# Two normalising stages of a graph network: scales by chunk of rows, scaling on ScalarE, loops overlaid

## The chip, the cores and the metric

One core of one Trainium2 chip runs the whole program. The metric is the device time of one execution in microseconds (us), the median of several runs.

## The reference

A graph with 12,500 nodes of 256 features and 200,000 edges passes an attention layer and a diffusion layer, and each result is added to its input and normalised over the 256 features:

```python
def _layernorm(x, axis=-1, eps=1e-05):
    m = jnp.mean(x, axis=axis, keepdims=True)
    v = jnp.var(x, axis=axis, keepdims=True)
    return (x - m) / jnp.sqrt(v + eps)

# attention: 16 heads; segment softmax over the edges of a node
    out = jax.ops.segment_sum((v[t] * attn[..., None]).reshape(e, DIM), s, num_segments=n)
# diffusion: 4 numbers ("stalk") a node
    x_stalk = x @ W_r + b_r
    diff = x_stalk[dst] - x_stalk[src]
    out = jnp.zeros_like(x_stalk).at[dst].add(diff).at[src].add(-diff)
    out = jax.nn.gelu(out @ W_o + b_o, approximate=False)
# the whole
    x = _layernorm(x + attention(x))
    x = _layernorm(x + diffusion(x))
```

## The kernel before

The program runs as a row of stages, each closed before the next begins: counting and sorting the edges, attention (`attend`), the first normalising stage (`finish_attention`, tiles named settle), diffusion (`diffuse`), and the last stage (`finish`). All node rows stay in SBUF in `sums`, 98 blocks of 128 rows with 256 features and 16 softmax denominators; the normalising stages walk them in 14 chunks of 7 blocks. `finish_attention` first takes the reciprocal of all denominators in one operation, then VectorE divides each chunk, adds the chunk of `x` that a DMA brought, and takes its statistics; when all 14 chunks are through, means and scales of all rows are worked out in one go. Only then does a second loop centre and scale each chunk on VectorE, while TensorE transposes it and multiplies it by `W_r`, and ScalarE copies the transposes and writes the normalised rows back; one DMA stores all stalks at the end. `finish` has the same form: a loop that expands the flow with `W_o` on TensorE, takes Gelu on ScalarE, adds it and takes statistics on VectorE; then the scales of all rows; then a loop in which VectorE centres and scales a chunk into one of two buffers and a DMA stores it. The loops are hardware loops with two chunks a turn.

Of the kernel before, what the change touches and what calls it, by code (L numbers as in the profile page):

```python
# [15 lines left out]
ACT = mybir.ActivationFunctionType  # L16
# [1155 lines left out]
def chunk_rows(sums, g):  # L1172
    return sums[:, bass.ds(g * CHUNK, CHUNK), 0:DIM]


def move_chunks(engine, move):

    move(0, 0, 0, CHUNK, P)
    move(0, 1, CHUNK, CHUNK, P)
    with engine.Fori(1, HALF - 1) as i:  # L1180
        for h in range(2):
            move(i, h, (2 * i + h) * CHUNK, CHUNK, P)
    move(HALF - 1, 0, (CHUNKS - 2) * CHUNK, CHUNK, P)
    move(HALF - 1, 1, (CHUNKS - 1) * CHUNK, WHOLE, P)
    move(HALF - 1, 1, NB - 1, 1, NLAST)


class Norm:

    def __init__(self, nc, k):  # L1190
        self.nc = nc
        self.all_stats = k.sb("all_stats", [P, NB, 6])
        self.mean = k.sb("mean", [P, NB])
        self.scale = k.sb("scale", [P, NB])
        self.gap = k.sb("gap", [P, NB])
        self.between = k.sb("between", [P, NB])
        self.within = k.sb("within", [P, NB])
        self.normal = k.sb("normal", [P, 2, CHUNK, DIM])
        self.rows_ready = k.sem("rows_ready")
        self.stats_ready = k.sem("stats_ready")  # L1200
        self.step = k.sem("step")
        self.guarded = k.sem("guarded")
        self.rooted = k.sem("rooted")
        self.centred = k.sem("centred")
        self.normalised = k.sem("normalised")

    def take(self, sums, g):

        for j in range(CHUNK):
            self.nc.vector.bn_stats(self.all_stats[:, bass.ds(g * CHUNK + j, 1), :].rearrange("p a w -> p (a w)"),  # L1210
                                    sums[:, bass.ds(g * CHUNK + j, 1), 0:DIM].rearrange("p a n -> p (a n)")).then_inc(self.stats_ready, 1)

    def combine(self, dve):

        n = [0]

        def then(ins):
            n[0] += 1
            ins.then_inc(self.step, 1)
            dve.wait_ge(self.step, n[0])  # L1220
        v = self.nc.vector
        m0, m1 = self.all_stats[:, :, 1], self.all_stats[:, :, 4]
        s0, s1 = self.all_stats[:, :, 2], self.all_stats[:, :, 5]
        dve.wait_ge(self.stats_ready, NB)
        then(v.tensor_tensor(self.mean[:, :], m0, m1, ALU.add))
        then(v.tensor_scalar(self.mean[:, :], self.mean[:, :], 0.5, None, ALU.mult))
        then(v.tensor_tensor(self.gap[:, :], m0, m1, ALU.subtract))
        then(v.tensor_scalar(self.gap[:, :], self.gap[:, :], 0.5, None, ALU.mult))
        then(v.tensor_tensor(self.between[:, :], self.gap[:, :], self.gap[:, :], ALU.mult))
        then(v.tensor_tensor(self.within[:, :], s0, s1, ALU.add))  # L1230
        then(v.tensor_scalar(self.within[:, :], self.within[:, :], 1.0 / DIM, NORM_EPS, ALU.mult, ALU.add))
        v.tensor_tensor(self.within[:, :], self.within[:, :], self.between[:, :], ALU.add).then_inc(self.guarded, 1)
        dve.wait_ge(self.rooted, 1)
        then(v.reciprocal(self.scale[:, :], self.between[:, :]))

    def root(self, act):
        act.wait_ge(self.guarded, 1)
        self.nc.scalar.activation(self.between[:, :], self.within[:, :], ACT.Sqrt).then_inc(self.rooted, 1)

    def apply(self, dve, sums, g, h):  # L1240

        v = self.nc.vector
        v.tensor_tensor(self.normal[:, h], chunk_rows(sums, g), spread(self.mean[:, bass.ds(g * CHUNK, CHUNK)], DIM), ALU.subtract).then_inc(self.centred, 1)  # L1243
        dve.wait_ge(self.centred, g + 1)
        v.tensor_tensor(self.normal[:, h], self.normal[:, h], spread(self.scale[:, bass.ds(g * CHUNK, CHUNK)], DIM), ALU.mult).then_inc(self.normalised, 1)  # L1245


def finish_attention(nc, k, c, x, sums, W_r, b_r, stalk, stalks_dram):
# [14 lines left out]
    kept = k.sem("kept")  # L1263
# [5 lines left out]
    with nc.Block() as block:  # L1269
        @block.sync  # L1270
        def _(sp):
            sp.dma_start(weight[:, :, :], W_r.rearrange("(a p) n -> p a n", p=P)).then_inc(weights_in, 16)
            sp.dma_start(bias[:, :], b_r.rearrange("(a n) -> a n", a=1).to_broadcast([P, STALK])).then_inc(weights_in, 16)

            def load(i, h, b, blocks, rows):

                need(sp, norm.rows_ready, 2 * i + h - 1)
                sp.dma_start(xs[0:rows, h, 0:blocks, :] if blocks > 1 else xs[0:rows, h, CHUNK - 1:CHUNK, :],
                             x[bass.ds(b * P, blocks * rows), :].rearrange("(j p) n -> p j n", p=rows)).then_inc(x_in[h], 16)
            move_chunks(sp, load)  # L1280

            sp.wait_ge(stalk_ready, CHUNKS)
            sp.dma_start(stalks_dram.rearrange("(b p) s -> p b s", p=P), stalk[:, :, :]).then_inc(stalks_out, 16)
            sp.wait_ge(stalks_out, 16)
            sp.wait_ge(weights_in, 32)

        @block.vector
        def _(dve):
            nc.vector.tensor_scalar(inverse[:, :, :], sums[:, :, DIM:], SOFT_EPS, None, ALU.add).then_inc(den_step, 1)
            dve.wait_ge(den_step, 1)  # L1290
            nc.vector.reciprocal(inverse[:, :, :], inverse[:, :, :]).then_inc(den_step, 1)
            dve.wait_ge(den_step, 2)

            def mix(i, last):
                for h in range(2):
                    g = 2 * i + h
                    values = chunk_rows(sums, g).rearrange("p b (h d) -> p b h d", h=H)

                    need(dve, norm.rows_ready, g)
                    nc.vector.tensor_tensor(values, values, inverse[:, bass.ds(g * CHUNK, CHUNK), :].unsqueeze(3).to_broadcast([P, CHUNK, H, DV]), ALU.mult).then_inc(mixed, 1)  # L1300
                    if not (isinstance(g, int) and g == 0):
                        norm.take(sums, g - 1)
                    dve.wait_ge(mixed, g + 1)

                    dve.wait_ge(x_in[h], 16 * i + (32 if last and h == 1 else 16))
                    nc.vector.tensor_tensor(chunk_rows(sums, g), chunk_rows(sums, g), xs[:, h], ALU.add).then_inc(norm.rows_ready, 1)
            rounds_ahead(dve, HALF, mix)
            dve.wait_ge(norm.rows_ready, CHUNKS)
            norm.take(sums, CHUNKS - 1)
            norm.combine(dve)  # L1310
            dve.wait_ge(weights_in, 32)

            def add_bias(g, h):
                dve.wait_ge(stalked, g + 1)
                nc.vector.tensor_tensor(stalk[:, bass.ds(g * CHUNK, CHUNK), :], stalk_ps[h][:, 0:CHUNK * STALK].rearrange("p (j s) -> p j s", s=STALK),
                                        over(bias[:, :], CHUNK), ALU.add).then_inc(stalk_ready, 1)

            def normalise(i):
                for h in range(2):
                    g = 2 * i + h  # L1320

                    need(dve, turned, 4 * (g - 1))
                    need(dve, kept, g - 1)
                    norm.apply(dve, sums, g, h)
                    if not (isinstance(g, int) and g == 0):
                        add_bias(g - 1, 1 - h)
            rounds(dve, HALF, normalise)
            add_bias(CHUNKS - 1, 1)

        @block.scalar  # L1330
        def _(act):
            norm.root(act)

            def body(i):
                for h in range(2):
                    g = 2 * i + h

                    need(act, stalked, g - 1)
                    for u, (j, n) in enumerate(PAIRS):
                        act.wait_ge(turned, 4 * g + u + 1)  # L1340
                        nc.scalar.activation(normalT[:, h, j:j + n], normalT_ps[u][:, 0:n], ACT.Copy).then_inc(turned_copied, 1)
                    act.wait_ge(norm.normalised, g + 1)
                    nc.scalar.activation(chunk_rows(sums, g), norm.normal[:, h], ACT.Copy).then_inc(kept, 1)
            rounds(act, HALF, body)
            act.wait_ge(kept, CHUNKS)

        @block.tensor
        def _(pe):
            pe.wait_ge(weights_in, 32)

            def body(i):
                for h in range(2):
                    g = 2 * i + h
                    pe.wait_ge(norm.normalised, g + 1)
                    for u, (j, n) in enumerate(PAIRS):

                        need(pe, turned_copied, 4 * (g - 1) + u + 1)
                        for t in range(n):
                            for a in range(2):
# [414 lines left out]
```

## Time and profile before

| what | us |
|---|---|
| median of 3 runs | 7914.18 (7902.74 to 7915.47) |
| the profiled execution, own time / its span | 7906.29 / 7904.6 |
| first VectorE instruction of the first normalising stage | 5310.0 |
| first instructions of diffusion | 5561.4 |
| first VectorE instruction of the last stage | 7757.9 |
| the store of a chunk of output, issue to landing | 4.1 |
| the load of a chunk of x, issue to landing | 5.0 |

Positions are from the start of the span. Over the whole span PE is busy 83%, VectorE (DVE) 72%, ScalarE (ACT) 53%, GpSimd (POOL) 63%; the two stages of the change make up 251 and 147 us of it. A busy share of the whole says little about them, so stretches of the trace are read one by one. PEclk is the granted clock of TensorE, as a share of full speed.

### The profile page before, as it was taken

The page shows a single profiled execution, that of the slowest core. Times are in us where ns is not written, and L with a number is a line of the kernel's source. Part 1 is how long each engine was busy: PE and PEld are TensorE (multiplying, and loading weights), DVE is VectorE, ACT ScalarE, POOL GpSimd, SP SyncE. Part 2 cuts the span into 40 slices and gives each one's busy share as a digit, 9 for nine tenths or more (in the row PEclk, how much of TensorE's full clock was granted, in tenths as well). Part 3 has the DMA queues.
Part 4 walks back from the last instruction along what each step waited for, and adds up shares of the span by engine and source line. Part 5 has one row for each costly group of instructions (what it writes and reads, how often), then busy time and mean ns, then how long its engine had stood idle before and what let it go on. Part 6 is the DMA issues. An engine that isn't in the chain of part 4 may idle for free. (4 is left out here: it accounts for less than half of the span.)

```text
span 7904.6 us, 190542 instructions
## 1 busy us (share of the span) xinstructions
PE 6554.7 (83%) x42474; PEld 4849.9 (61%) x42475; DVE 5696.0 (72%) x21099; ACT 4209.5 (53%) x12397; POOL 4949.0 (63%) x4940
## 2 busy tenths in 40 slices
PE   8877777777776999999999999975688888888884
PEld 6655555556555777777777777765344444444443
DVE  6777777777776888888888888876455555555557
ACT  0133333333334666666666666632677777777773
POOL 0177777777774666666666666630677777777771
PEclk9987877787877999999999999985788888888887
DMA  4011111111114556555556655561200100011012
GB/s 146 12 39 37 39 37 39 37 39 37 39 36 128 164 166 168 163 167 163 163 164 168 168 163 167 164 121 47 15 14 14 14 14 14 14 14 14 14 14 67
DMA packets 653240, 633.14 MB, mean 80 GB/s; under 512 B 186600, under 2 KB 568143, under 8 KB 653008
## 3 DMA queue, kind: packets, MB, share of 16 engines
q0 software_dynamic: 211328, 358.86, 19.0%
q1 hardware_dynamic: 413456, 246.43, 11.3%
q10 hardware_dynamic: 28224, 25.70, 1.0%
q14 instruction: 201, 1.65, 0.1%
q8 instruction: 31, 0.51, 0.0%
HBM read 540.28 MB, written 90.16 MB: 80 GB/s over the span
## 5 line engine op out<-in xcount | busy, mean ns | idle before, releaser
L799 POOL DMA_INDIRECT attend_kv<-kv_dram,attend_rec x1680 | 1736.1, 1033 | 1152.3 <-PE attend_sum_ps L1082 642.7
L1448 POOL DMA_INDIRECT diffuse_far<-stalks_dram,diffuse_rec x1680 | 1668.3, 993 | 804.7 <-issue 510.1
L591 POOL DMA_INDIRECT records_dram<-sort_rec,sort_row x1564 | 1540.1, 985 | 524.2 <-issue 468.9
L1561 PE MATMUL diffuse_flow_ps<-diffuse_placed,diffuse_dst_hot 128*128 128x392 f32 x3360 | 1650.6, 607 | 223.0 <-DVE diffuse_placed L1524 222.2
L1082 PE MATMUL attend_sum_ps<-attend_kv,attend_hot 128*128 128x272 f32 x3360 | 1129.6, 422 | 109.0 <-DVE attend_kv L932 93.8
L576 ACT ACTIVATE sort_table<-sort_table_ps 128x98 f32<-128x98 f32 x1568 | 399.6, 255 | 1309.7 <-PE sort_table_ps L535 1225.7
L1524 DVE SCALAR_TENSOR_TENSOR diffuse_placed<-all_row,diffuse_of,diffuse_differs 128x392 f32<-128x392 f32 x1680 | 1006.0, 619 | 0.1
L499 PE MATMUL sort_other_ps<-all_ident,sort_src_f 128*128 128x128 f32 x1568 | 578.8, 369 | 463.9 <-DVE sort_junk_r L458 453.0
L953 DVE TENSOR_TENSOR all_sums<-all_sums,attend_sum_ps 128x272 f32 x1680 | 722.8, 430 | 248.5 <-PE attend_sum_ps L1082 240.0
L538 PE MATMUL sort_first_ps<-sort_table,sort_hot_pT 128*128 128x98 f32 x3136 | 861.5, 365 | 0.0
L1561 PEld LDWEIGHTS diffuse_flow_ps<-diffuse_placed,diffuse_dst_hot 128*128 128x128 f32 x3360 | 573.0, 214 | 246.3 <-DVE diffuse_placed L1524 221.7
L538 PEld LDWEIGHTS sort_first_ps<-sort_table,sort_hot_pT 128*128 128x128 f32 x3136 | 627.7, 248 | 109.5 <-issue 25.0
L499 PEld LDWEIGHTS sort_other_ps<-all_ident,sort_src_f 128*128 128x128 f32 x1568 | 263.0, 168 | 635.2 <-DVE sort_junk_r L458 600.7
L1082 PEld LDWEIGHTS attend_sum_ps<-attend_kv,attend_hot 128*128 128x128 f32 x3360 | 522.9, 196 | 166.7 <-issue 103.5
L820 ACT ACTIVATE attend_hot<-all_row,attend_rec 128x128 f32<-128x128 f32 x1680 | 534.0, 390 | 129.4 <-PE attend_sum_ps L1082 129.4
L1075 PE MATMUL attend_qk_ps<-attend_q,attend_hotT 128*128 128x128 f32 x3360 | 600.6, 275 | 0.0
L458 DVE SCALAR_TENSOR_TENSOR sort_junk_r<-sort_other_ps,sort_src_f,sorting_after 128x128 bf16<-128x128 f32 x1568 | 541.4, 345 | 65.2 <-PE sort_other_ps L499 46.8
L932 DVE TENSOR_TENSOR attend_kv<-attend_kv 128x512 f32<-128x512 f32 x840 | 569.5, 678 | 0.0
L1570 PEld LDWEIGHTS diffuse_near_ps<-diffuse_stalk_parts,diffuse_hotT 128*128 128x128 bf16 x1680 | 191.9, 114 | 599.2 <-issue 550.4
L1075 PEld LDWEIGHTS attend_qk_ps<-attend_q,attend_hotT 128*128 128x128 f32 x3360 | 517.4, 194 | 68.3 <-issue 1.2
L1505 DVE TENSOR_TENSOR diffuse_differs<-diffuse_far,diffuse_near 128x32 f32<-128x32 f32 x210 | 41.2, 196 | 714.5 <-DMA diffuse_far<-stalks_dram,diffuse_rec 714.5
L1074 PE MATMUL attend_qk_ps<-attend_rpe,attend_recT 114*128 114x256 bf16 x1680 | 465.6, 277 | 91.6 <-ACT attend_hotT L828 90.0
(238 smaller groups left out, 14555.6 us busy)
## 6 DMA issues: line engine op xcount, KB each, us to landing
attend_q<-queries_dram SPq DMA_DIRECT2D x1680, 64.0 KB
attend_kv<-kv_dram,attend_rec POOLq DMA_INDIRECT x1680
diffuse_far<-stalks_dram,diffuse_rec POOLq DMA_INDIRECT x1680
records_dram<-count_blank SPq DMA_DIRECT2D x30, 868.0 KB, 18.7
attend_rec<-records_dram SPq DMA_DIRECT2D x210, 124.0 KB
diffuse_rec<-records_dram SPq DMA_DIRECT2D x210, 124.0 KB
records_dram<-sort_rec,sort_row POOLq DMA_INDIRECT x1564
kv_dram<-sort_kv ACTq DMA_DIRECT2D x98, 192.0 KB
```

The lines of the kernel that those rows point to most:

```text
L458: nc.vector.scalar_tensor_tensor(junk_r[:, j], other_ps[j % 2][:, :], src_f[:, h, j:j + 1], c["after"][:, :], ALU.is_equal, ALU.mult, accu ...
L499: nc.tensor.transpose(other_ps[j % 2][:, :], src_f[:, h, j:j + 1].to_broadcast([P, P]), c["ident"][:, :]).then_inc(turned, 1)
L538: nc.tensor.matmul(first_ps[j % 2][:, :], hot_pT[:, j % 2], table[:, j % 2], start=True, stop=True).then_inc(looked_up, 1)
L591: nc.gpsimd.indirect_dma_start(rec_dram[:, :], bass.IndirectOffsetOnAxis(ap=row[0:parts, h, j:j + 1], axis=0), rec[0:parts, h, j], None).t ...
L799: nc.gpsimd.indirect_dma_start(kv[:, turn.slot, t, 0:DH + DIM], None, kv_dram[:, :], bass.IndirectOffsetOnAxis(ap=rec[:, turn.slot, t, DST ...
L932: nc.vector.tensor_tensor(values, values, pair[:, :, DH + DIM:].unsqueeze(3).to_broadcast([P, 2, H, DV]), ALU.mult).then_inc(weighted, 1)
L953: nc.vector.tensor_tensor(into, into, sum_ps[t % 2][:, 0:SUM], ALU.add).then_inc(tile_added, 1)
L1075: last = nc.tensor.matmul(qk_ps[u % 2][:, w, 0:DH], hotT[:, turn.slot, t], q[:, t], start=False, stop=True)
L1082: nc.tensor.matmul(sum_ps[t % 2][:, 0:SUM], hot[:, s.slot, t], kv[:, s.slot, t, DH:], start=True, stop=True).then_inc(tile_summed, 1)
L1448: nc.gpsimd.indirect_dma_start(far[:, turn.slot, t], None, stalks_dram[:, :], bass.IndirectOffsetOnAxis(ap=rec[:, turn.slot, t, DST:DST + ...
L1524: nc.vector.scalar_tensor_tensor(placed[:, t], spread(c["row"][:, 0:NB], STALK), of[:, turn.slot, t:t + 1], over(differs[:, turn.slot, t], ...
L1561: nc.tensor.matmul(flow_ps[:, :, :], dst_hot[:, turn.slot, t], placed[:, t], start=False, stop=False).then_inc(tile_into, 1)
```

## The change

- Mean and variance of a block come from `bn_aggr`, one instruction for each block, in place of eight operations over all 98 blocks; guard, root, reciprocal and shift (-mean x scale) are worked out for one chunk (in the last stage the root for batches of 5, 5 and 4 chunks).
- Centring and scaling are one ScalarE activation for each block (Identity with scale and bias by row), in place in `sums`. The two VectorE operations for each chunk, the buffer `normal` and the copy back are gone; stores and transposes read `sums`.
- In the first stage the reciprocals of the denominators are taken by chunk, and the two loops become one: VectorE works on chunk g while chunk g-1 is measured, g-2 gets its scales, g-3 or so is scaled, and g-5 gets its bias. TensorE transposes a chunk ahead of the products of the one before. Stalks are stored by chunk (all loads of x are issued ahead of these stores on the same queue).
- In the last stage all flows are copied into place in one operation ahead of the loop, TensorE and ScalarE turn the flow of a chunk ahead, and ScalarE scales chunks 0 to 6 within the loop, the rest after it.
- Hardware loops are gone in both stages; the code is written out.

The diff, with the lines that it removes left out (they stand above):

```diff
@@ -1170,79 +1170,72 @@
 def chunk_rows(sums, g):
...
+    return sums[:, g * CHUNK:(g + 1) * CHUNK, 0:DIM]
+def move_chunks(move):
+    for g in range(CHUNKS - 1):
+        move(g, 0, CHUNK, P)
+    move(CHUNKS - 1, 0, WHOLE, P)
+    move(CHUNKS - 1, WHOLE, 1, NLAST)
 class Norm:
     def __init__(self, nc, k):
         self.nc = nc
         self.all_stats = k.sb("all_stats", [P, NB, 6])
...
+        self.moments = k.sb("moments", [P, NB, 2])
+        self.guarded_var = k.sb("guarded_var", [P, NB])
+        self.deviation = k.sb("deviation", [P, NB])
         self.scale = k.sb("scale", [P, NB])
...
+        self.shift = k.sb("shift", [P, NB])
         self.rows_ready = k.sem("rows_ready")
         self.stats_ready = k.sem("stats_ready")
...
+        self.merged = k.sem("merged")
         self.guarded = k.sem("guarded")
         self.rooted = k.sem("rooted")
...
+        self.inverted = k.sem("inverted")
+        self.scales_ready = k.sem("scales_ready")
         self.normalised = k.sem("normalised")
...
+    def take(self, dve, sums, g):
+        dve.wait_ge(self.rows_ready, g + 1)
+        for b in range(g * CHUNK, (g + 1) * CHUNK):
+            self.nc.vector.bn_stats(self.all_stats[:, b, :], sums[:, b, 0:DIM]).then_inc(self.stats_ready, 1)
+    def merge(self, dve, g):
+        dve.wait_ge(self.stats_ready, CHUNK * (g + 1))
+        for b in range(g * CHUNK, (g + 1) * CHUNK):
+            self.nc.vector.bn_aggr(self.moments[:, b, :], self.all_stats[:, b, :]).then_inc(self.merged, 1)
+    def guard(self, dve, g):
+        mine = slice(g * CHUNK, (g + 1) * CHUNK)
+        dve.wait_ge(self.merged, CHUNK * (g + 1))
+        self.nc.vector.tensor_scalar(self.guarded_var[:, mine], self.moments[:, mine, 1], NORM_EPS, None, ALU.add).then_inc(self.guarded, 1)
+    def root(self, act, first, last):
+        mine = slice(first * CHUNK, last * CHUNK)
+        act.wait_ge(self.guarded, last)
+        self.nc.scalar.activation(self.deviation[:, mine], self.guarded_var[:, mine], ACT.Sqrt).then_inc(self.rooted, last - first)
+    def invert(self, dve, g):
+        mine = slice(g * CHUNK, (g + 1) * CHUNK)
+        dve.wait_ge(self.rooted, g + 1)
+        self.nc.vector.reciprocal(self.scale[:, mine], self.deviation[:, mine]).then_inc(self.inverted, 1)
+    def centre(self, dve, g):
+        mine = slice(g * CHUNK, (g + 1) * CHUNK)
+        dve.wait_ge(self.inverted, g + 1)
+        self.nc.vector.scalar_tensor_tensor(self.shift[:, mine], self.moments[:, mine, 0], -1.0, self.scale[:, mine], ALU.mult, ALU.mult).then_inc(self.scales_ready, 1)
+    def apply(self, act, sums, g):
+        act.wait_ge(self.scales_ready, g + 1)
+        for b in range(g * CHUNK, (g + 1) * CHUNK):
+            self.nc.scalar.activation(sums[:, b, 0:DIM], sums[:, b, 0:DIM], ACT.Identity, bias=self.shift[:, b:b + 1], scale=self.scale[:, b:b + 1]).then_inc(self.normalised, 1)
 def finish_attention(nc, k, c, x, sums, W_r, b_r, stalk, stalks_dram):
@@ -1260,7 +1253,6 @@
     x_in = [k.sem(f"x_in{h}") for h in range(2)]
     den_step = k.sem("den_step")
     mixed = k.sem("mixed")
...
     turned = k.sem("turned")
     turned_copied = k.sem("turned_copied")
     stalked = k.sem("stalked")
@@ -1272,102 +1264,105 @@
             sp.dma_start(weight[:, :, :], W_r.rearrange("(a p) n -> p a n", p=P)).then_inc(weights_in, 16)
             sp.dma_start(bias[:, :], b_r.rearrange("(a n) -> a n", a=1).to_broadcast([P, STALK])).then_inc(weights_in, 16)
...
+            def load(g, j, blocks, rows):
+                need(sp, norm.rows_ready, g - 1)
+                b = g * CHUNK + j
+                sp.dma_start(xs[0:rows, g % 2, j:j + blocks, :], x[b * P:b * P + blocks * rows, :].rearrange("(j p) n -> p j n", p=rows)).then_inc(x_in[g % 2], 16)
+            move_chunks(load)
+            for g in range(CHUNKS):
+                sp.wait_ge(stalk_ready, g + 1)
+                sp.dma_start(stalks_dram[g * CHUNK * P:(g + 1) * CHUNK * P, :].rearrange("(b p) s -> p b s", p=P),
+                             stalk[:, g * CHUNK:(g + 1) * CHUNK, :]).then_inc(stalks_out, 16)
+            sp.wait_ge(stalks_out, 16 * CHUNKS)
             sp.wait_ge(weights_in, 32)
         @block.vector
         def _(dve):
             nc.vector.tensor_scalar(inverse[:, :, :], sums[:, :, DIM:], SOFT_EPS, None, ALU.add).then_inc(den_step, 1)
             dve.wait_ge(den_step, 1)
...
+            def invert_sums(g):
+                mine = inverse[:, g * CHUNK:(g + 1) * CHUNK, :]
+                nc.vector.reciprocal(mine, mine).then_inc(den_step, 1)
+            def divide(g):
+                dve.wait_ge(den_step, g + 2)
+                values = chunk_rows(sums, g).rearrange("p b (h d) -> p b h d", h=H)
+                nc.vector.tensor_tensor(values, values, inverse[:, g * CHUNK:(g + 1) * CHUNK, :].unsqueeze(3).to_broadcast([P, CHUNK, H, DV]), ALU.mult).then_inc(mixed, 1)
+            def add_x(g):
+                dve.wait_ge(mixed, g + 1)
+                dve.wait_ge(x_in[g % 2], 16 * (g // 2 + 1) + (16 if g == CHUNKS - 1 else 0))
+                nc.vector.tensor_tensor(chunk_rows(sums, g), chunk_rows(sums, g), xs[:, g % 2], ALU.add).then_inc(norm.rows_ready, 1)
+            def add_bias(g):
                 dve.wait_ge(stalked, g + 1)
...
+                nc.vector.tensor_tensor(stalk[:, g * CHUNK:(g + 1) * CHUNK, :], stalk_ps[g % 2][:, 0:CHUNK * STALK].rearrange("p (j s) -> p j s", s=STALK),
                                         over(bias[:, :], CHUNK), ALU.add).then_inc(stalk_ready, 1)
...
+            invert_sums(0)
+            for g in range(CHUNKS + 5):
+                if g + 1 < CHUNKS:
+                    invert_sums(g + 1)
+                if 0 <= g - 2 < CHUNKS:
+                    norm.invert(dve, g - 2)
+                if g < CHUNKS:
+                    divide(g)
+                if 0 <= g - 2 < CHUNKS:
+                    norm.centre(dve, g - 2)
+                if 0 <= g - 1 < CHUNKS:
+                    norm.take(dve, sums, g - 1)
+                if g < CHUNKS:
+                    add_x(g)
+                if 0 <= g - 1 < CHUNKS:
+                    norm.merge(dve, g - 1)
+                    norm.guard(dve, g - 1)
+                if g == 4:
+                    dve.wait_ge(weights_in, 32)
+                if 0 <= g - 5 < CHUNKS:
+                    add_bias(g - 5)
         @block.scalar
         def _(act):
...
+            def copy_turned(g):
+                need(act, stalked, g - 1)
+                for u, (j, n) in enumerate(PAIRS):
+                    act.wait_ge(turned, 4 * g + u + 1)
+                    nc.scalar.activation(normalT[:, g % 2, j:j + n], normalT_ps[u][:, 0:n], ACT.Copy).then_inc(turned_copied, 1)
+            for g in range(CHUNKS + 2):
+                if g < CHUNKS:
+                    norm.root(act, g, g + 1)
+                if 0 <= g - 1 < CHUNKS:
+                    norm.apply(act, sums, g - 1)
+                if g >= 2:
+                    copy_turned(g - 2)
         @block.tensor
         def _(pe):
             pe.wait_ge(weights_in, 32)
...
+            def turn(g):
+                for u, (j, n) in enumerate(PAIRS):
+                    pe.wait_ge(norm.normalised, CHUNK * g + j + n)
+                    need(pe, turned_copied, 4 * (g - 1) + u + 1)
+                    for t in range(n):
+                        for a in range(2):
+                            last = nc.tensor.transpose(normalT_ps[u][:, t, a * P:(a + 1) * P], sums[:, g * CHUNK + j + t, a * P:(a + 1) * P], c["ident"][:, :])
+                    last.then_inc(turned, 1)
+            def make_stalks(g):
+                need(pe, stalk_ready, g - 1)
+                for u, (j, n) in enumerate(PAIRS):
+                    pe.wait_ge(turned_copied, 4 * g + u + 1)
+                    for t in range(j, j + n):
+                        for a in range(2):
+                            last = nc.tensor.matmul(stalk_ps[g % 2][:, t * STALK:(t + 1) * STALK], normalT[:, g % 2, t, a * P:(a + 1) * P], weight[:, a], start=(a == 0), stop=(a == 1))
+                last.then_inc(stalked, 1)
+            for g in range(CHUNKS + 1):
+                if g < CHUNKS:
+                    turn(g)
+                if g:
+                    make_stalks(g - 1)
 def diffuse(nc, k, c, stalk, stalks_dram, rec_dram, packed, flow):
@@ -1598,36 +1593,35 @@
     norm = Norm(nc, k)
     weight = k.sb("weight", [P, CHUNK, DIM])
...
+    flows = k.sb("flows", [P, CHUNKS, P])
+    flow_at = flows[:, :, 0:CHUNK * WITH_ONE].rearrange("p g (j s) -> p g j s", s=WITH_ONE)
     flowT = k.sb("flowT", [P, 2, P])
     bent = k.sb("bent", [P, 2, CHUNK, DIM])
     PAIRS = [(0, 2), (2, 2), (4, 2), (6, 1)]
+    BATCHES = [(0, 5), (5, 10), (10, CHUNKS)]
     flowT_ps = [k.ps(f"flowT_ps{h}", [P, P]) for h in range(2)]
     wide_ps = [k.ps(f"wide_ps{u}", [P, 2, DIM]) for u in range(4)]
     cleared = k.sem("cleared")
     weights_in = k.sem("weights_in")
...
     turned = k.sem("turned")
     turned_copied = k.sem("turned_copied")
     widened = k.sem("widened")
     bent_ready = k.sem("bent_ready")
...
+    rows_out = k.sem("rows_out")
     with nc.Block() as block:
         @block.sync
         def _(sp):
...
+            sp.wait_ge(cleared, 1)
             for j in range(CHUNK):
                 sp.dma_start(weight[j * WITH_ONE:j * WITH_ONE + STALK, j, :], W_o).then_inc(weights_in, 16)
                 sp.dma_start(weight[j * WITH_ONE + STALK:(j + 1) * WITH_ONE, j, :], b_o.rearrange("(a n) -> a n", a=1)).then_inc(weights_in, 16)
...
+            def store(g, j, blocks, rows):
+                sp.wait_ge(norm.normalised, CHUNK * g + j + blocks)
+                b = g * CHUNK + j
+                sp.dma_start(out[b * P:b * P + blocks * rows, :].rearrange("(j p) n -> p j n", p=rows), sums[0:rows, b:b + blocks, 0:DIM]).then_inc(rows_out, 16)
+            move_chunks(store)
+            sp.wait_ge(rows_out, 16 * (CHUNKS + 1))
             sp.wait_ge(weights_in, 32 * CHUNK)
         @block.vector
@@ -1636,73 +1630,82 @@
             nc.vector.memset(flows[:, :, :], 0.0).then_inc(cleared, 1)
             dve.wait_ge(cleared, 2)
             nc.vector.memset(flow_at[:, :, :, STALK:], 1.0).then_inc(cleared, 1)
...
+            nc.vector.tensor_scalar(flow_at[:, :, :, 0:STALK], flow.rearrange("p (g j) s -> p g j s", j=CHUNK), 1.0, None, ALU.mult).then_inc(cleared, 1)
+            def add_bent(g):
+                dve.wait_ge(bent_ready, 4 * (g + 1))
+                nc.vector.tensor_tensor(chunk_rows(sums, g), chunk_rows(sums, g), bent[:, g % 2], ALU.add).then_inc(norm.rows_ready, 1)
+            for g in range(CHUNKS):
+                add_bent(g)
+                if g:
+                    norm.take(dve, sums, g - 1)
+                    norm.merge(dve, g - 1)
+                    norm.guard(dve, g - 1)
+                for first, last in BATCHES:
+                    if g == last + 1:
+                        for done in range(first, last):
+                            norm.invert(dve, done)
+                        for done in range(first, last):
+                            norm.centre(dve, done)
+            norm.take(dve, sums, CHUNKS - 1)
+            norm.merge(dve, CHUNKS - 1)
+            norm.guard(dve, CHUNKS - 1)
+            first, last = BATCHES[-1]
+            for done in range(first, last):
+                norm.invert(dve, done)
+            for done in range(first, last):
+                norm.centre(dve, done)
         @block.scalar
         def _(act):
...
+            def copy_turned(g):
+                act.wait_ge(turned, g + 1)
+                need(act, widened, 4 * (g - 1))
+                nc.scalar.activation(flowT[:, g % 2], flowT_ps[g % 2][:, :], ACT.Copy).then_inc(turned_copied, 1)
+            def bend(g):
+                need(act, norm.rows_ready, g - 1)
+                for u, (j, n) in enumerate(PAIRS):
+                    act.wait_ge(widened, 4 * g + u + 1)
+                    nc.scalar.activation(bent[:, g % 2, j:j + n], wide_ps[u][:, 0:n], ACT.Gelu).then_inc(bent_ready, 1)
+            copy_turned(0)
+            scaled = 0
+            for g in range(CHUNKS):
+                if g + 1 < CHUNKS:
+                    copy_turned(g + 1)
+                bend(g)
+                for first, last in BATCHES:
+                    if g == last:
+                        norm.root(act, first, last)
+                if g >= BATCHES[0][1] + 2:
+                    norm.apply(act, sums, scaled)
+                    scaled += 1
+            first, last = BATCHES[-1]
+            norm.root(act, first, last)
+            for done in range(scaled, CHUNKS):
+                norm.apply(act, sums, done)
         @block.tensor
         def _(pe):
+            pe.wait_ge(cleared, 4)
             pe.wait_ge(weights_in, 32 * CHUNK)
...
+            def turn(g):
+                need(pe, turned_copied, g - 1)
+                nc.tensor.transpose(flowT_ps[g % 2][:, :], flows[:, g], c["ident"][:, :]).then_inc(turned, 1)
+            def widen(g):
+                pe.wait_ge(turned_copied, g + 1)
+                for u, (j, n) in enumerate(PAIRS):
+                    need(pe, bent_ready, 4 * (g - 1) + u + 1)
+                    for t in range(n):
+                        last = nc.tensor.matmul(wide_ps[u][:, t], flowT[:, g % 2], weight[:, j + t], start=True, stop=True)
+                    last.then_inc(widened, 1)
+            turn(0)
+            for g in range(CHUNKS):
+                if g + 1 < CHUNKS:
+                    turn(g + 1)
+                widen(g)
 def graph_network(nc, x, src, dst, edge_attr, Wqkv, bqkv, Wk_rpe, bk_rpe, Wq_rpe, bq_rpe, W_r, b_r, W_o, b_o, out, scratch):
```

## Rows read from the trace of the kernel before

**Rows 1.** Groups by shape: count | busy us, mean ns | idle before

```profile
L1291 DVE RECIPROCAL settle_inverse<-settle_inverse 128x1568 f32<-128x1568 f32 x1 | 10.0, 9953 | 0.0
...
L1684 ACT ACTIVATE finish_bent<-finish_wide_ps 128x256 f32<-128x256 f32 x14 | 5.3, 378 | 0.0
```

**Rows 2.** Busy time by stretch; header row, then the four loops

```profile
core 0: us, PE busy (x) PEld busy (x) DVE busy (x) ACT busy (x) POOL busy (x), PEclk, DMA share, GB/s
...
5321.00:5411.00 90.00, 0.00 (x0) 0.00 (x0) 87.24 (x126) 0.00 (x0) 0.00 (x0) 0.50 0.39 122
...
5416.00:5520.00 104.00, 100.86 (x553) 100.89 (x554) 57.95 (x41) 47.64 (x66) 0.00 (x0) 0.58 0.00 0
...
7772.00:7840.00 68.00, 46.18 (x194) 35.17 (x194) 65.07 (x134) 31.65 (x67) 0.00 (x0) 0.94 0.00 0
7840.00:7905.00 65.00, 0.00 (x0) 0.00 (x0) 56.03 (x28) 0.00 (x0) 0.00 (x0) 0.50 0.57 197
```

**Rows 3.** Timeline, end of the first stage: start us, us, engine, line

```profile
5527.90 0.40 SPq L1283 DMA_DIRECT2D stalks_dram<-all_stalk  x1
...
5561.48 0.17 DVE L1486 MEMSET diffuse_zero_mat<- 128x128 f32 x1 [33.61 <-PEq L1269]
```

More of the change, by code:

```diff
@@ L1172, in chunk_rows @@
 def chunk_rows(sums, g):
[L1173 to L1185, printed above, removed]
+    return sums[:, g * CHUNK:(g + 1) * CHUNK, 0:DIM]
[4 more added lines that the diff above has]
+    move(CHUNKS - 1, WHOLE, 1, NLAST)
 class Norm:
@@ L1213, in combine @@
[L1213 to L1245, printed above, removed]
+    def take(self, dve, sums, g):
+        dve.wait_ge(self.rows_ready, g + 1)
+        for b in range(g * CHUNK, (g + 1) * CHUNK):
+            self.nc.vector.bn_stats(self.all_stats[:, b, :], sums[:, b, 0:DIM]).then_inc(self.stats_ready, 1)
@@ L1273, in _ @@
             sp.dma_start(bias[:, :], b_r.rearrange("(a n) -> a n", a=1).to_broadcast([P, STALK])).then_inc(weights_in, 16)
[L1275 to L1284, printed above, removed]
+            def load(g, j, blocks, rows):
[8 more added lines that the diff above has]
+            sp.wait_ge(stalks_out, 16 * CHUNKS)
             sp.wait_ge(weights_in, 32)
@@ L1290, in _ @@
             dve.wait_ge(den_step, 1)
[L1291 to L1306, printed above, removed]
@@ L1316, in add_bias @@
                                         over(bias[:, :], CHUNK), ALU.add).then_inc(stalk_ready, 1)
[L1318 to L1328, printed above, removed]
+            invert_sums(0)
@@ L1330, in _ @@
         @block.scalar
         def _(act):
[L1332 to L1343, printed above, removed]
@@ L1349, in _ @@
             pe.wait_ge(weights_in, 32)
[L1351 to L1359, printed above, removed]
-                                last = nc.tensor.transpose(normalT_ps[u][:, t, a * P:(a + 1) * P], norm.normal[:, h, j + t, a * P:(a + 1) * P], c["ident"][:, :])
-                        last.then_inc(turned, 1)
-                    need(pe, stalk_ready, g - 1)
-                    for u, (j, n) in enumerate(PAIRS):
-                        pe.wait_ge(turned_copied, 4 * g + u + 1)
-                        for t in range(j, j + n):
-                            for a in range(2):
-                                last = nc.tensor.matmul(stalk_ps[h][:, t * STALK:(t + 1) * STALK], normalT[:, h, t, a * P:(a + 1) * P], weight[:, a], start=(a == 0), stop=(a == 1))
-                    last.then_inc(stalked, 1)
@@ L1609, in finish @@
     weights_in = k.sem("weights_in")
-    flow_copied = k.sem("flow_copied")
     turned = k.sem("turned")
@@ L1614, in finish @@
     bent_ready = k.sem("bent_ready")
-    rows_out = [k.sem(f"rows_out{h}") for h in range(2)]
+    rows_out = k.sem("rows_out")
     with nc.Block() as block:
@@ L1622, in _ @@
                 sp.dma_start(weight[j * WITH_ONE + STALK:(j + 1) * WITH_ONE, j, :], b_o.rearrange("(a n) -> a n", a=1)).then_inc(weights_in, 16)
-            def store(i, h, b, blocks, rows):
-                sp.wait_ge(norm.normalised, 2 * i + h + 1)
-                sp.dma_start(out[bass.ds(b * P, blocks * rows), :].rearrange("(j p) n -> p j n", p=rows),
-                             norm.normal[0:rows, h, 0:blocks, :] if blocks > 1 else norm.normal[0:rows, h, CHUNK - 1:CHUNK, :]).then_inc(rows_out[h], 16)
-            move_chunks(sp, store)
-            sp.wait_ge(rows_out[0], 16 * HALF)
-            sp.wait_ge(rows_out[1], 16 * (HALF + 1))
+            def store(g, j, blocks, rows):
[4 more added lines that the diff above has]
+            sp.wait_ge(rows_out, 16 * (CHUNKS + 1))
             sp.wait_ge(weights_in, 32 * CHUNK)
@@ L1638, in _ @@
             nc.vector.memset(flow_at[:, :, :, STALK:], 1.0).then_inc(cleared, 1)
-            dve.wait_ge(cleared, 3)
-            def lend(g, h):
-                need(dve, turned, g - 1)
-                nc.vector.tensor_scalar(flow_at[:, h, :, 0:STALK], flow[:, bass.ds(g * CHUNK, CHUNK), :], 1.0, None, ALU.mult).then_inc(flow_copied, 1)
-            lend(0, 0)
-            def add(i, last):
-                for h in range(2):
-                    g = 2 * i + h
-                    if not (last and h == 1):
-                        need(dve, norm.rows_ready, g)
-                        lend(g + 1, 1 - h)
-                    else:
-                        dve.wait_ge(norm.rows_ready, g)
-                    if not (isinstance(g, int) and g == 0):
-                        norm.take(sums, g - 1)
-                    dve.wait_ge(bent_ready, 4 * (g + 1))
-                    nc.vector.tensor_tensor(chunk_rows(sums, g), chunk_rows(sums, g), bent[:, h], ALU.add).then_inc(norm.rows_ready, 1)
@@ L1660, in _ @@
-            rounds_ahead(dve, HALF, add)
-            dve.wait_ge(norm.rows_ready, CHUNKS)
-            norm.take(sums, CHUNKS - 1)
-            norm.combine(dve)
-            def normalise(i):
-                for h in range(2):
-                    need(dve, rows_out[h], 16 * i)
-                    norm.apply(dve, sums, 2 * i + h, h)
-            rounds(dve, HALF, normalise)
+            nc.vector.tensor_scalar(flow_at[:, :, :, 0:STALK], flow.rearrange("p (g j) s -> p g j s", j=CHUNK), 1.0, None, ALU.mult).then_inc(cleared, 1)
@@ L1672, in _ @@
+            norm.take(dve, sums, CHUNKS - 1)
[6 more added lines that the diff above has]
+                norm.centre(dve, done)
         @block.scalar
         def _(act):
-            def body(i):
-                for h in range(2):
-                    g = 2 * i + h
-                    act.wait_ge(turned, g + 1)
-                    need(act, widened, 4 * (g - 1))
-                    nc.scalar.activation(flowT[:, h], flowT_ps[h][:, :], ACT.Copy).then_inc(turned_copied, 1)
-                    need(act, norm.rows_ready, g - 1)
-                    for u, (j, n) in enumerate(PAIRS):
-                        act.wait_ge(widened, 4 * g + u + 1)
-                        nc.scalar.activation(bent[:, h, j:j + n], wide_ps[u][:, 0:n], ACT.Gelu).then_inc(bent_ready, 1)
@@ L1685, in _ @@
-            rounds(act, HALF, body)
-            norm.root(act)
+            def copy_turned(g):
[7 more added lines that the diff above has]
+                    nc.scalar.activation(bent[:, g % 2, j:j + n], wide_ps[u][:, 0:n], ACT.Gelu).then_inc(bent_ready, 1)
@@ L1688, in _ @@
+            for done in range(scaled, CHUNKS):
+                norm.apply(act, sums, done)
         @block.tensor
         def _(pe):
+            pe.wait_ge(cleared, 4)
             pe.wait_ge(weights_in, 32 * CHUNK)
-            def body(i):
-                for h in range(2):
-                    g = 2 * i + h
-                    pe.wait_ge(flow_copied, g + 1)
-                    need(pe, turned_copied, g - 1)
-                    nc.tensor.transpose(flowT_ps[h][:, :], flows[:, h], c["ident"][:, :]).then_inc(turned, 1)
-                    pe.wait_ge(turned_copied, g + 1)
-                    for u, (j, n) in enumerate(PAIRS):
-                        need(pe, bent_ready, 4 * (g - 1) + u + 1)
-                        for t in range(n):
-                            last = nc.tensor.matmul(wide_ps[u][:, t], flowT[:, h], weight[:, j + t], start=True, stop=True)
-                        last.then_inc(widened, 1)
```

26 lines of the change are left out of this document (removed).

## The prediction

> The change acts in two short stages: the one after attention (VectorE from 5310 us, diffusion starting at 5561, 251 us) and the last (7757 to the end, 147 us). The two long ones stay as they are.
>
> First stage before: one reciprocal of 9.95 us alone [rows 1]; the mixing loop, bound by VectorE, 90 us or 6.4 a chunk; only then the normalising loop, bound by TensorE, busy 100.86 of 104 us at a clock of 0.58 [rows 2]; last one stalk store, issued at 5527.90, with nothing running until 5561.48 [rows 3]. The change overlays the two loops and cuts the store into chunks, most of which leave earlier. VectorE then has per chunk 6.4, 0.7 of reciprocal, and my estimate of 1.9 for seven aggregations and four small operations: 9.0. ScalarE needs seven scalings of about 0.38 [rows 1], copies of 2.3, under 6; TensorE's 100.86 us over 13 chunks are 7.8, so VectorE binds, narrowly. 14 x 9.0 is 126, 1 to start, 17 for the last chunk to pass all engines, 5 for its store: 149. Saved: 102 us.
>
> Last stage: VectorE's 68 us loop becomes longer by aggregations, near 6.3 a chunk or 88 us, and each early Sqrt makes ScalarE wait for VectorE and change tables, some 7 us of stall, twice. In return the 65 us loop of scaling and storing, idle on VectorE during stores [rows 2], shrinks to seven chunks of 2.7 us plus a store and the last root, 24 us. With 14 us of start that is 140 against 147. Saved: 7 us.
>
> Sum: 7914 - 109 = 7805 us. Main uncertainties are the aggregation, which these rows don't price (at 0.4 us each 30 us come back), and whether scaling or storing sets the tail.
>
> The strongest way to slower is that the 2200 us of diffusion, entered 100 us sooner from another clock history, run 6% slower, which gives 7937 us.
>
> I predict 7805 us, 7770 to 7842, with chances of 0.96 for faster, 0.02 for the same and 0.02 for slower.

## The result and the profile after

| | us |
|---|---|
| before, median of 4 runs | 7914.83 (7902.74 to 7915.86) |
| changed, median of 4 runs | 7788.49 (7786.53 to 7798.24) |
| ratio of the means of these runs | 0.9846, 95% interval 0.9829 to 0.9863 |
| span of the profiled execution | 7904.6 before, 7785.9 after |

The kernel is 126 us faster by the medians (1.6%; 1.5% by the ratio of the means). In the profiled executions, each stage is taken from its first VectorE instruction to that of the next stage; the first row runs from the start of the span:

| stretch, us | before | after |
|---|---|---|
| up to the first normalising stage | 5310.0 | 5311.9 |
| first normalising stage | 251.5 | 148.7 |
| diffusion | 2196.4 | 2194.3 |
| last stage | 146.7 | 131.0 |

So 103 us come from the first of the two stages and 16 from the last. The long stages did not move.

Busy time by stretch of the changed kernel (the columns are those of [rows 2]): two stretches of the first stage's single loop, four of its end, then the last stage's loop and its tail.

```profile
5370.00:5380.00 10.00, 10.00 (x60) 10.00 (x61) 9.97 (x28) 7.25 (x17) 0.00 (x0) 0.62 0.30 96
...
5390.00:5400.00 10.00, 8.51 (x52) 8.45 (x52) 9.97 (x24) 7.58 (x18) 0.00 (x0) 0.65 0.47 146
...
5410.00:5420.00 10.00, 10.00 (x50) 9.95 (x49) 9.78 (x27) 6.15 (x15) 0.00 (x0) 0.50 1.54 8
5420.00:5430.00 10.00, 10.00 (x49) 10.00 (x49) 4.45 (x27) 9.44 (x22) 0.00 (x0) 0.50 0.11 5
5430.00:5440.00 10.00, 10.00 (x65) 10.00 (x63) 0.19 (x1) 6.44 (x14) 0.00 (x0) 0.67 0.04 1
5440.00:5450.00 10.00, 10.00 (x49) 10.00 (x49) 0.19 (x1) 2.07 (x4) 0.00 (x0) 0.50 0.05 4
...
7698.00:7730.00 32.00, 21.00 (x75) 16.88 (x75) 25.95 (x90) 23.23 (x50) 0.00 (x0) 0.80 0.25 86
...
7756.00:7786.00 30.00, 0.00 (x0) 0.00 (x0) 0.73 (x9) 25.57 (x51) 0.00 (x0) 0.50 0.63 213
```

Before, VectorE's and TensorE's loops stood one behind the other: TensorE idle in 5321 to 5411, VectorE a bit over half busy in 5416 to 5520 [rows 2]. Now VectorE (third busy time) is full while TensorE (first) is nearly full. But look at 5420 to 5450: VectorE runs out of work and TensorE is still full. Its granted clock is 0.50 from 5410 to 5430 and from 5440 to 5450, the lower of its two levels (1.2 of 2.4 GHz), and 0.67 in between, a mix of the two.

The work of each engine in the whole first stage, the sum of stretches from 5311 to 5457 (TensorE is the first number after PE, VectorE is DVE):

```profile
sum 146.00, PE 110.40 PEld 109.26 DVE 111.05 ACT 76.70 POOL 0.00; mean PE 36.80 PEld 36.42 DVE 37.02 ACT 25.57 POOL 0.00
```

The small operations of the changed kernel, as instructions on one tile (duration in ns: min/median/max); the last line is a group by shape (count | busy us, mean ns | idle before). In place of the 14 reciprocals of the first line a single one stood before [rows 1]:

```profile
L1286 DVE RECIPROCAL settle_inverse<-settle_inverse x14: 795/844/852, 5312.9 to 5405.4; 128x112 f32<-128x112 f32 x14
...
L1297 DVE TENSOR_TENSOR all_sums<-all_sums,settle_xs x14: 2005/2008/2026, 5318.4 to 5417.8; 128x1792 f32<-128x1792 f32 x14
...
L1212 DVE BATCH_NORM_AGGREGATE settle_moments<-settle_all_stats x98: 146/151/182, 5327.2 to 5424.0; 128x2 f32<-128x6 f32 x98
...
L1238 ACT ACTIVATE all_sums<-all_sums,settle_shift,settle_scale 128x256 f32<-128x256 f32 x98 | 49.5, 589 | 0.0
```

The first addition of x starts at 5318.4 and the last at 5417.8, 13 steps later: VectorE's pace is 7.65 us a chunk. The last one ends at 5419.8.

TensorE's second batch of transposes, from which on it hardly stops, and the timeline at the stage's end:

```profile
5347.62 2.85 PEld L1350 LDWEIGHTS settle_normalT_ps<-all_ident,all_sums 128*128 128x128 f32 x14 [7.57 <-ACT all_sums L1238]
...
5429.92 3.49 PEld L1359 LDWEIGHTS settle_stalk_ps<-settle_weight,settle_normalT 128*128 128x128 f32 x28
...
5435.65 6.09 PEld L1359 LDWEIGHTS settle_stalk_ps<-settle_weight,settle_normalT 128*128 128x128 f32 x28
...
5441.48 3.04 PEld L1350 LDWEIGHTS settle_normalT_ps<-all_ident,all_sums 128*128 128x128 f32 x14
...
5444.50 12.07 PEld L1359 LDWEIGHTS settle_stalk_ps<-settle_weight,settle_normalT 128*128 128x128 f32 x56
...
5456.70 0.19 DVE L1301 TENSOR_TENSOR all_stalk<-settle_stalk_ps,settle_bias 128x28 f32<-128x28 f32 x1 [5.79 <-PE settle_stalk_ps L1359]
5460.60 0.17 DVE L1481 MEMSET diffuse_zero_mat<- 128x128 f32 x1 [3.71 <-PEq L1261]
```

The 14 products of a chunk (28 records in the trace, two for each) took 3.49 us where the clock was mostly the higher one (0.81 from 5429 to 5433) and 6.09 at the lower one; the last two chunks ran at the lower, 12.07 us. After the last bias only 3.7 us pass before diffusion, where VectorE was idle for 33.6 us before [rows 3].

### The profile page after: what moved, and what is told of

Same layout as the page of the kernel before. It is cut to its first block and busy times, and to the rows that moved or that the text cites. A ratio compares the mean times of both kernels' runs of the same rounds, so it can differ in the third digit from the quotient of the medians.

```text
span 7785.9 us, 190111 instructions
## 1 busy us (share of the span) xinstructions
PE 6560.5 (84%) x42474; PEld 4862.5 (62%) x42475; DVE 5606.4 (72%) x21305; ACT 4284.1 (55%) x12598; POOL 4948.3 (64%) x4940
```

## The experiments

Stage lengths below are from the first VectorE instruction of the stage to that of the next. The first stage has the same instructions in the changed kernel and in two of the runs below (those that change only the last stage), and it took 148.7, 143.3 and 145.8 us in them, with a granted clock that differed. So a difference of less than about 5 us in this stage says nothing by itself. Each stage length is of one execution, the profiled one. The ratios of the first four runs are to the kernel before, run beside them, at a median of 7908.77 us.

### The two loops one behind the other again

```diff
-            for g in range(CHUNKS + 5):   # one loop: reciprocals, division, scales, bias
+            for g in range(CHUNKS + 1):
+                if g + 1 < CHUNKS:
+                    invert_sums(g + 1)
+                if g < CHUNKS:
+                    divide(g)
...
+                if g >= 1:
+                    norm.merge(dve, g - 1)
+                    norm.guard(dve, g - 1)
+            dve.wait_ge(weights_in, 32)
+            for g in range(CHUNKS + 3):
+                if g < CHUNKS:
+                    norm.invert(dve, g)
+                    norm.centre(dve, g)
+                if g >= 3:
+                    add_bias(g - 3)
```

> The changed kernel, but in the first normalising stage VectorE first divides, adds and measures all 14 chunks and only then gives the scales chunk by chunk (every operation is the same, stores by chunk too). Theory A, overlaying the two loops is the main cause: the first loop takes 14 x 7.3 = 102 us, the second is bound by TensorE at 7.9 a chunk or 111, so the stage grows from 149 to about 222 us, the kernel from 7788 to about 7860. Rival B, the cheaper operations (aggregation, scaling on ScalarE, no buffer) are what shortened it: the second loop then runs at ScalarE's 5.4 a chunk, 76 us, the stage takes about 185 us, the kernel about 7824.

Measured: 7855.55 us median, ratio to before 0.9932 (0.9916 to 0.9949); the first stage 220.1 us. Waits from 5425 to 5535 of this kernel (engine, line, what it waited for, us, times, longest):

```profile
PE settle_normalT_ps L1349 <- ACT all_sums L1238: 111.7, 1, 111.7
DVE all_stalk L1301 <- PE settle_stalk_ps L1358: 92.3, 14, 8.4
```

TensorE's first transpose comes 111.7 us after its last work, and from then on VectorE waits for products. Busy time by stretch:

```profile
5320.00:5425.00 105.00, 0.00 (x0) 0.00 (x0) 102.40 (x253) 1.37 (x4) 0.00 (x0) 0.50 0.35 115
5425.00:5531.00 106.00, 102.66 (x588) 101.85 (x588) 5.92 (x37) 75.90 (x165) 0.00 (x0) 0.61 0.06 3
```

Theory A holds (222 expected): the second loop is TensorE's, 106 us, though ScalarE had only 76 us of work in it, which is rival B's number. The overlay is worth 220.1 - 148.7 = 71 us, given the operations of the changed kernel. The ratios agree: 0.9932 against 0.9846 is 68 us of 7914.8, with intervals that lie apart.

### One store of all stalks

```diff
-            for g in range(CHUNKS):
-                sp.wait_ge(stalk_ready, g + 1)
-                sp.dma_start(stalks_dram[g * CHUNK * P:(g + 1) * CHUNK * P, :].rearrange("(b p) s -> p b s", p=P),
-                             stalk[:, g * CHUNK:(g + 1) * CHUNK, :]).then_inc(stalks_out, 16)
+            sp.wait_ge(stalk_ready, CHUNKS)
+            sp.dma_start(stalks_dram.rearrange("(b p) s -> p b s", p=P), stalk[:, :, :]).then_inc(stalks_out, 16)
```

> The changed kernel with one store of all stalks at the end of the first stage instead of 14. Theory A, the store was in the open and is now hidden: the stage's end is later by the landing time of the whole store, 33.1 us, less that of the last small one, 3.6: 29.5 us more, kernel 7818 us. Rival: the transfer is slow because it is issued as one, or the small stores disturb the loads of x and the loop, so that less is gained: under 15 us more.

Measured: 7808.8 us median, ratio 0.9879 (0.9862 to 0.9895); the first stage 178.6 us, 29.9 more than with 14 stores. The store and what waited for the stage's end in this kernel:

```profile
L1273 SPq DMA_DIRECT2D stalks_dram<-all_stalk x1: 395/395/395, 5445.2 to 5445.2; - x1
...
DMA to landing us min/median/max: 35.4/35.4/35.4
...
DVE diffuse_zero_mat L1479 <- PEq L1261: 36.0, 1, 36.0
```

and the 14 stores of the changed kernel:

```profile
L1274 SPq DMA_DIRECT2D stalks_dram<-all_stalk x14: 359/476/2452, 5405.8 to 5456.9; - x14
...
DMA to landing us min/median/max: 3.0/7.1/11.8
```

Theory A holds by the trace. The ratios differ by somewhat less (0.0033 of 7914.8 is 26 us), with intervals that just touch. The small stores start only at 5405.8, since all loads of x are issued ahead of them on the same queue, and still all but the last are through in time.

### The last stage of the kernel before

The first stage is that of the changed kernel; `finish` and its class `Norm` are as they stood before.

```diff
-    norm = Norm(nc, k)
+    norm = OldNorm(nc, k)
...
```

> The first normalising stage of the changed kernel with the last stage of the kernel before. Theory A, the stages add up: the last stage takes 147 us instead of 131, the kernel 16 us more, about 7804 us. Rival, some of the gain of the last stage is only moved from diffusion (or the other way round): the difference is under 8 or over 24 us.

Measured: 7803.05 us median, ratio 0.9865 (0.9849 to 0.9882); the last stage 146.2 us against 131.0, diffusion 2193.2. Theory A holds by the trace: the stages add up. The intervals of the two ratios overlap, but the length of the last stage repeats well: 131.0 to 131.2 us in the five profiled kernels that have it in its new form, 146.7 and 146.2 in the two that have the old one. The first stage was 143.3 us here with the same instructions; the stretch in which the changed kernel's TensorE ran at the low clock, and the whole first stage:

```profile
5410.00:5430.00 20.00, 19.56 (x119) 19.48 (x117) 19.45 (x63) 13.90 (x32) 0.00 (x0) 0.66 0.91 51
...
5318.00:5458.00 140.00, 100.24 (x588) 98.93 (x588) 110.58 (x295) 76.45 (x169) 0.00 (x0) 0.62 0.41 94
```

The granted clock is 0.66 in the first, against 0.50 in the changed kernel from 5410 to 5430. Over the whole stage the same TensorE instructions took 100.2 us here and 110.4 in the changed kernel, while VectorE's work was equal (110.6 and 111.1).

### Half of the products left out

The stalks use only the first 128 of the 256 features; all else is as in the changed kernel.

```diff
-                        for a in range(2):
+                        for a in range(1):
...
-                            ... weight[:, a], start=(a == 0), stop=(a == 1))
+                            ... weight[:, a], start=True, stop=True)
```

> The changed kernel, leaving out half of the products that make the stalks (only the first 128 of 256 features). Theory A, TensorE at half clock falls behind VectorE near the end of the first stage and sets its end: TensorE needs 6.1 us a chunk instead of 9.1, keeps pace with VectorE's 7.75, and the stage ends some 20 us earlier, kernel near 7768 us. Rival, VectorE's chain sets the end as forecast: only the last chunk's own products are shorter, 3 us less, kernel 7785 us.

Measured: 7773.68 us median, ratio 0.9827 (0.9808 to 0.9846); the first stage 132.4 us, 16.3 less than in the changed kernel. The additions of x:

```profile
L1297 DVE TENSOR_TENSOR all_sums<-all_sums,settle_xs x14: 2002/2006/2025, 5324.3 to 5423.7; 128x1792 f32<-128x1792 f32 x14
```

13 steps in 99.4 us: the loop's pace is the same 7.65 us, so TensorE does not set it. From the end of the last addition to the last bias it is now 20.4 us (5425.7 to 5446.1), where the changed kernel takes 36.9. The whole difference lies there. Theory A holds by the trace, with 16 instead of 20 us, where the rival has 3. VectorE's chain does not set the end. The intervals of the two ratios overlap, so the medians alone (15 us apart) would not show it.

### The reciprocal in one operation

```diff
             def invert_sums(g):
-                mine = inverse[:, g * CHUNK:(g + 1) * CHUNK, :]
-                nc.vector.reciprocal(mine, mine).then_inc(den_step, 1)
+                if g == 0:
+                    nc.vector.reciprocal(inverse[:, :, :], inverse[:, :, :]).then_inc(den_step, 1)
...
-                dve.wait_ge(den_step, g + 2)
+                dve.wait_ge(den_step, 2)
```

> The changed kernel with the reciprocal of all softmax denominators taken in one operation ahead of the loop of the first stage, as before the change. Theory A, TensorE sets the end and VectorE's total work is about the same (9.95 us once against 14 x 0.84 = 11.8): the first transposes start some 7 us later, the loop is 0.85 us a chunk faster, and the stage stays within 5 us of 149, the kernel within 5 us of 7788. Rival, the reciprocals by chunk hide what stood alone before: 9 to 10 us more, 7798 us.

Measured on another chip: 7806.23 us median, beside 7928.73 of the kernel before there, ratio 0.9845 (0.9828 to 0.9861), within 0.0001 of that of the changed kernel. The first stage took 151.6 us, 2.9 more than 148.7, as theory A has it (within 5 us), and less than the rival's 9 to 10. But the granted clock differed again, so a fairer partner is the run with one store, in which TensorE had as much work. From the first VectorE instruction to the last bias this kernel took 147.1 us and that one 142.4; the stretches, this kernel's first:

```profile
5319.00:5466.50 147.50, 105.47 (x588) 104.33 (x588) 111.74 (x282) 77.02 (x169) 0.00 (x0) 0.59 0.40 89
...
5302.50:5445.20 142.70, 105.37 (x588) 104.17 (x588) 110.57 (x295) 76.89 (x169) 0.00 (x0) 0.59 0.29 90
```

So taking reciprocals by chunk may be worth some 5 us, about the 5.5 us by which TensorE's first transpose comes later here (30.6 us into the stage instead of 25.1). One pair of executions does not settle whether it is 3 or 5.

### One root for all chunks of the last stage

```diff
-    BATCHES = [(0, 5), (5, 10), (10, CHUNKS)]
+    BATCHES = [(0, CHUNKS)]
```

> The changed kernel with one root for all 14 chunks at the end of the last stage's loop, so that no chunk is scaled or stored within the loop. Theory A, scaling early is worth more than the two halts it costs: the loop takes 14 x 5.1 = 72 us instead of 88, but ScalarE then scales 98 blocks at 0.49 us, 48, with root and last store 56 us instead of 30: the last stage takes about 141 us instead of 131, the kernel 7798 us. Rival, the halts cost as much as they bring: the stage takes 131 us or less.

Measured on the same chip as the one above: 7804.78 us median, ratio 0.9843 (0.9826 to 0.9859); the last stage 139.8 us against 131.0. The timeline of this kernel's end:

```profile
7748.51 1.28 ACT L1223 ACT_TABLE_LOAD   x1 [14.48 <-DVE finish_guarded_var L1217]
...
7751.26 48.23 ACT L1238 ACTIVATE all_sums<-all_sums,finish_shift,finish_scale 128x256 f32<-128x256 f32 x98 [1.17 <-DVE finish_shift L1233]
```

By the trace theory A holds (141 expected): early scaling is worth 9 us of that stage. The ratio does not show it: this execution's first stage was 145.8 us, 3 us shorter, and the intervals are 13 us wide to either side.

## Why the time came out within the forecast

**The main cause.** The kernel before took 7914.8 us and the changed one 7788.5. The first normalising stage gave 102.8 of the 118.7 us by which the profiled executions differ. With the two loops put one behind the other again, all else kept, that stage took 220.1 us instead of 148.7: 71 us come from overlaying VectorE's mixing (divide, add x, measure) and TensorE's transposes and products. With only the one store of all stalks put back it took 178.6 us: 30 us come from storing by chunk, under the work. These two make 101 of the 103, and the other 2 are less than the 5 us by which this stage scatters. Reciprocals by chunk lie within that scatter too: with a single one put back the stage took 151.6 us. The same comes out from the other side: with the loops apart and all other changes in place the stage took 220.1 us against 251.5 before, 31 less, and 30 of these are the store. So as long as the loops stand apart, the aggregation instruction, the scaling on ScalarE, the missing buffer and the written-out loops do not shorten the stage by more than that scatter: the second loop is bound by TensorE, busy 102.7 of 106 us, against 100.9 of 104 in the kernel before.

**What the overlay needs.** In one loop an engine's work of both loops adds up. In the kernel before, VectorE (third busy time) was busy 160.6 us in this stage, in the changed one 111, mostly because the centring and scaling of 14 chunks, 57 us, went to ScalarE:

```profile
5310.00:5528.00 218.00, 108.51 (x588) 108.45 (x588) 160.64 (x179) 52.63 (x72) 0.00 (x0) 0.55 0.19 59
```

An estimate from this: one loop made of the old operations could not have ended before some 161 us, so the cheaper operations are a condition of a part of the 71 us. No run shows that loop.

**The first stage: the right sum by luck, two terms wrong against each other.** The forecast had 149 us: VectorE at 9.0 us a chunk as the binder, 126; 1 to start; 17 for the last chunk to pass all engines; 5 for its store. Measured were 148.7, but not by that path. The step that failed is that VectorE binds, narrowly, at 9.0 us a chunk against TensorE's 7.8. TensorE's price was right: 110.4 us in the stage are 7.9 a chunk. VectorE's was too high: its pace was 7.65 us a chunk. The forecast gave 1.9 us to seven aggregations and four small operations, which take 0.9 from start to start (the seven aggregations 0.6), and the mixing took 6.1 instead of 6.4. So the comparison comes out the other way, and TensorE sets the end.

In figures: up to the end of VectorE's last addition it was 108 us, 19 less than the forecast's 127. From there to the last bias it was 37 us instead of 17, and 4 instead of 5 to diffusion. TensorE gets its first transposes only 25 us into the stage, works almost without a gap from 36 us on (107.0 of 109.2 us busy), and still has 36.9 us of its 110.4 before it when VectorE's last addition ends. With half of the products left out, the pace of VectorE's loop stayed at 7.65 us a chunk and the stage ended 16 us sooner, all of it behind the last addition (20.4 us instead of 36.9). So with little backlog the last chunk's way comes near the forecast's 17 us; the 16 us more are the backlog of TensorE.

How large the backlog is depends on the clock. Transposes and products of a chunk take 3.04 + 6.09 = 9.1 us at the lower level, more than VectorE's 7.65, and the products alone come down to 3.5 us where the clock is mostly the higher. From 5410 to 5430 us the granted clock was 0.50. With the same first stage and another last one, TensorE's instructions took 100.2 us at a mean clock of 0.62 instead of 110.4 at 0.57, and the stage 143.3 us instead of 148.7. Why the clock differed between executions is open.

**The store was right.** The 33.6 us before diffusion in which every engine was idle were forecast to go but for the last piece; 3.7 us are left. The Trainium skill, "DMA: Bandwidth & Descriptors", section "Rules for kernel authors", advises to coalesce many small transfers into one. Here the total went the other way, since the one transfer of 196 KB stood alone behind the work (landed after 33.1 us before the change, 35.4 with the one store put back) and 13 of the 14 pieces of 14 KB lie under it. Piece for piece the trace agrees with the rule: a piece landed after 3.0 us at the least and 7.1 in the median, so 14 in a row would take at least 42 us (an estimate from 3.0).

**The last stage: 16 us gained where 7 were forecast.** 140 us had been put together from 14 for the start, 88 for VectorE's loop, 14 for two halts at the early roots, and 24 for the tail. The trace has 13.3, 72.8, 15.1 and 29.8. The halts were sized well: VectorE waits 15.1 us in its loop for ScalarE, which waits for the statistics before it takes a root and loads a table before the root and one after it. Waits of the last stage (us, times, longest; the longest wait of the first row is the start's 9.3):

```profile
DVE all_sums L1637 <- ACT finish_bent L1670: 24.4, 6, 9.3
ACT L1223 <- DVE finish_guarded_var L1217: 21.5, 3, 11.4
```

and one such halt in the timeline:

```profile
7696.65 1.28 ACT L1223 ACT_TABLE_LOAD   x1 [11.38 <-DVE finish_guarded_var L1217]
...
7698.36 1.28 ACT L1670 ACT_TABLE_LOAD   x1
...
7701.54 2.02 DVE L1637 TENSOR_TENSOR all_sums<-all_sums,finish_bent 128x1792 f32<-128x1792 f32 x1 [4.97 <-ACT finish_bent L1670]
```

The loop itself was mis-sized, about 5.1 us a chunk (2.02 adding, 2.31 statistics, 0.59 aggregation, 0.18 guard) instead of 6.3. About half of that is the price of the aggregation again; the other half is that the forecast started from 68 us for the old loop, in which adding and statistics with a flow copy for each chunk took only 64.4, 4.6 a chunk; and the flow copy is no longer in the loop. The tail was mis-sized the other way: a scaling was taken at the 0.38 us of a Gelu of the same shape, and takes 0.59, or 0.49 from one to the next, 24.2 us for 49 blocks. The Trainium skill, "ScalarE: Activation LUTs", section "What ACT_TABLE_LOAD costs", has an activation at 186 ns + 0.833 ns an element, about 93 ns more for each operand read by pointer, and an overlap of about 93 ns between neighbours. By that an estimate for 256 elements with scale and bias by row is 585 ns, 492 from start to start; the trace agrees, with 589 and 24.16 us / 49 = 493. The errors left 9 us in favour of the change, and it is luck here too that they cancel in part. Early scaling itself pays: with one root for all chunks the last stage took 139.8 us, since ScalarE then scales all 98 blocks in the open (48.2 us). With the whole last stage of before, it took 146.2 us. What the other 6 us come from (scaling on ScalarE, flows copied ahead, loops written out) no run separates.

**The risk named did not come.** The forecast feared that diffusion would run 6% slower when entered sooner, from another clock history. It was entered 101 us sooner by position and took 2194.3 us against 2196.4, and 2187.9 to 2202.1 in the six variants.

## What to carry to other kernels

When two loops bound by different engines stand one behind the other over the same chunks, add up each engine's work over both loops: the overlaid loop ends no sooner than the largest of these sums, plus the time until that engine gets its first chunk. Here the sums were 111 us for VectorE and 110 for TensorE, two loops of 105 and 106 us became a stage of 149, and the overlay brought 71 us. An engine that just keeps pace and starts late ends with a backlog that comes out in full behind the loop, so price TensorE's work at both levels of its clock. Look for a transfer with all engines idle around it at the end of a stage: here 30 of 126 us came from cutting one into chunks. And for short instructions take the price of one with the same kinds of operands: scale and bias by row made a 256-element activation 0.59 us instead of 0.38.

## What the runs showed of the hardware

- Seven aggregations of statistics (six numbers to mean and variance) took 0.57 to 0.59 us together, 0.15 us each alone: some 0.08 us each in a row.
- The time of a reciprocal on VectorE grows with the elements: 9.95 us for 1568 elements a partition, 0.84 us for 112. A multiplication by the reciprocals over 1792 elements took 1.97 us.
- TensorE, 100% busy in 10 us stretches, had granted clocks from 0.50 to 0.67 in this stage. The same 14 products took 6.09 us at 0.50 and 3.49 in a stretch at 0.81; being busy did not keep the clock up.
